# Two-tile scatter groups in the second layer of a graph network, 196 tiles for 200, and two key loads on the ACT queue

## The chip, the cores and the metric

The kernel runs on one core of one Trainium2 chip. The metric is device time in microseconds (us) of one execution; lower is better. A profiled execution gives the trace from which all rows below come.

## The reference

The network has 100,000 nodes with 128 features and 25,000 edges (`src`, `dst`, and 32 attributes each). `dst` is sorted, and denser at low nodes: it is 100,000 times the square of a uniform number. Layer 0 normalises the nodes, adds to each node the messages of its edges, and runs two dense layers with a batch norm over all nodes after each. Layer 1 is a graph convolution that reads nodes at `dst` and adds into nodes at `src`:

```python
h = relu(layernorm(x))
agg = segment_sum(h[src] + relu(edge_attr @ We + be), dst, num_segments=N)
z = (1 + epsilon) * h + agg
z = relu(batchnorm(z @ W1 + b1)); z = relu(batchnorm(z @ W2 + b2))
x = x + z
h = relu(layernorm(x))
norm = deg_inv_sqrt[src] * deg_inv_sqrt[dst]      # degrees are counted on src
agg = segment_sum(norm[:, None] * h[dst], src, num_segments=N)
x = x + agg @ Wl.T + bl
```

## The kernel before

Edges lie in tiles of 128 (`P`), one edge on each partition. There are 196 tiles with edges; before, the lists are padded to 200 (`NTILE`), in 50 steps of four tiles (`NG`, `J`). Nodes run in 49 big blocks of 2048 in the first stage and in 98 blocks of 1024 (`NB`) afterwards. Five programs, one for each engine, are written out by hand in a fixed order and meet only through semaphores; SP issues nearly all plain DMAs, POOL all indirect ones. The stages, in order of time:

- **Norm and messages** (`layer_norm_and_messages`, to about 425 us). ACT applies the layer norm, SP stores the rows to a table in DRAM, POOL gathers `x[src]`, DVE makes the messages. The first 12 of 40 scatter groups (`PLACED`) get their duplicate sums here. The last store covers 106 partitions, the others 128.
- **Duplicate sums, degrees and scatter** (`scatter_and_first_pass`). A scatter is an indirect DMA that adds 128 rows into the table. It must not name a row twice, so a group of five tiles (`G1`) is cleaned first: DVE `compare` sets each tile's destinations against the group's *keys* (the same destinations, loaded as one row onto all partitions), PE `sums` adds up messages with the same destination, ACT `keep` copies the sums back, and `place` sends all but one of the equal edges to trash rows behind the table. Between them PE counts degrees (`counts`) from one-hot rows of DVE and step rows of ACT (`steps_c`). POOL scatters a group once its sums stand and the group before has landed. POOL's scatters of group 8 and later also wait until ACT has reported every store of the table (`n_landed`).
- **First pass**: 98 blocks, loaded once the scatter groups that touch them have landed, turned by PE, multiplied by W1. PE starts it after all 40 sums. **Second pass** and **third pass**: W2 twice, once for the statistics and once for the result; the third pass writes rows of 132 columns to `out`.
- **Layer 1** (in `third_pass_and_layer_1`). During the third pass POOL gathers `out[dst]`, four tiles a step, as blocks are reported landed. Afterwards each step k of four tiles runs through DVE `stats`, `invert` and `weigh`, ACT `root`, `relu` and a copy, PE `turn` and a product with Wl. Every two steps make one group of eight tiles (`G2`): DVE `compare` (eight comparisons of 128 to 1024 columns) and `place` (two small operations), PE `sums` (36 products of 128x128), ACT `keep`, and then POOL scatters the eight tiles. Before each of the groups 1 to 20 POOL gathers two tiles of inverse degrees that it left over (`LATE_TILES`), and before every group it waits until the group before has landed (`t_sent`).

## Time and profile before

| | us |
|---|---|
| median of 3 runs | 2003.53 (2001.22 to 2012.31) |
| the profiled execution | 2003.57 |
| its span in the trace | 2001.8 |
| PE busy in the span | 1449.5 (72%) |
| DVE busy | 1274.4 (64%) |
| ACT busy | 1193.0 (60%) |
| POOL busy | 1257.7 (63%) |
| layer-1 scatters on POOL (200) | 330.0 busy |

Between the span and the execution's time lie 1.8 us. No engine is busy throughout, since each stage has a limit of its own; a change in one stage has to be read from the waits of that stage. In the rows, a name before the arrow is written and the names after it are read; the number in square brackets is the idle time before the instruction and what ended it. The granted clock of PE is given as a share of 2.4 GHz.

### The profile page before, as it was taken

How to read it: one execution, taken by the hardware profiler on the slowest of the kernel's cores; microseconds unless marked ns; L12 is line 12 of the kernel's file. 1: busy time of each engine (PE TensorE's matmuls, PEld its weight loads, DVE VectorE, ACT ScalarE, POOL GpSimd, SP SyncE). 2: the span in 40 equal slices, each digit the busy share in tenths (PEclk: the TensorE clock that was granted, in tenths of full speed). 3: DMA queues.
4: the chain of work that ended last, by engine and by line, in shares of the span. 5: the costliest groups of instructions: out<-in, count | busy, mean ns of one | idle time of the engine just before them, and what ended most of it. 6: DMA issues, size and time to landing. Idle time of an engine off the chain costs nothing. (4 is left out here: it accounts for less than half of the span.)

```text
span 2001.8 us, 25920 instructions
## 1 busy us (share of the span) xinstructions
PE 1449.5 (72%) x7006; PEld 922.4 (46%) x7006; DVE 1274.4 (64%) x4175; ACT 1193.0 (60%) x1994; POOL 1257.7 (63%) x1024
## 2 busy tenths in 40 slices
PE   3655555529979999997999787777767889885020
PEld 1123233316659555553444344444436888885020
DVE  5989998936677444445777654454459999993000
ACT  3989898959962767675777565555554444441000
POOL 6676774526666666567771026566625888888876
PEclk9986666659999999998999898999987999997565
DMA  7999999943346999999665699999983444443333
GB/s 227 329 325 330 334 317 303 304 121 54 61 65 148 315 330 330 329 339 258 208 208 190 246 414 388 406 405 404 405 342 78 66 65 73 69 67 30 30 31 30
DMA packets 219804, 449.25 MB, mean 224 GB/s; under 512 B 70364, under 2 KB 122726, under 8 KB 213434
## 3 DMA queue, kind: packets, MB, share of 16 engines
q1 hardware_dynamic: 141156, 394.20, 54.3%
q0 software_dynamic: 76800, 53.41, 19.0%
q8 instruction: 47, 0.77, 0.2%
q14 instruction: 73, 0.60, 0.1%
q10 hardware_dynamic: 1728, 0.27, 0.1%
HBM read 279.81 MB, written 167.96 MB: 224 GB/s over the span
## 5 line engine op out<-in xcount | busy, mean ns | idle before, releaser
L192 POOL DMA_INDIRECT out_dram<-big,places x200 | 323.3, 1617 | 230.7 <-DMA out_dram<-big,places 128.5
L1194 POOL DMA_INDIRECT out_dram<-big,places x200 | 330.0, 1650 | 88.4 <-issue 71.1
L1178 POOL DMA_INDIRECT big<-out_dram,dst_i x200 | 203.6, 1018 | 255.5 <-SPq L1142 154.8
L1363 PE MATMUL psum<-work,w 128*128 128x512 f32 x392 | 205.7, 650 | 87.6 <-ACT work L1310 87.5
L480 POOL DMA_INDIRECT big<-in_x_dram,src_i x200 | 196.4, 982 | 85.5 <-issue 63.7
L592 ACT ACTIVATE big<-n_x,n_nm,n_rs 128x128 f32<-128x128 f32 x592 | 231.6, 482 | 27.5 <-issue 27.5
L705 POOL DMA_INDIRECT norm<-inv_sqrt_degree,src_i x200 | 198.2, 991 | 70.6 <-issue 62.8
L635 PE MATMUL psum<-WeB,g_eaT 128*128 128x512 f32 x100 | 92.3, 1022 | 153.8 <-ACT g_eaT L599 153.8
L1203 DVE TENSOR_SCALAR work<-work,cols 128x1024 f32<-128x1024 f32 x98 | 74.7, 762 | 185.4 <-ACT work L1318 185.4
L973 PE MATMUL psum<-work,w 128*128 128x512 f32 x392 | 184.4, 593 | 0.2 <-ACT work L1009 0.2
L1057 PE MATMUL psum<-work,w 128*128 128x512 f32 x392 | 171.4, 600 | 14.0 <-ACT work L1047 14.0
L1310 ACT ACTIVATE work<-work,bn_t,bn_s 128x1024 f32<-128x1024 f32 x66 | 81.8, 1239 | 151.5 <-DMA work<-y_feature_major 148.8
L663 DVE BATCH_NORM_STATS2 stat<-psum 128x512 f32 (+2 forms) x202 | 127.0, 672 | 50.3 <-PE psum L1057 50.3
L663 DVE BATCH_NORM_STATS2 stat<-work 128x6 f32<-128x512 f32 (+1 forms) x138 | 84.9, 659 | 102.5 <-ACT work L988 102.5
L1340 ACT ACTIVATE big<-psum 128x1024 f32<-128x1024 f32 x25 | 25.7, 1026 | 198.6 <-PE psum L1395 198.6
L1363 PEld LDWEIGHTS psum<-work,w 128*128 128x128 f32 x392 | 69.3, 197 | 153.8 <-issue 89.4
L997 ACT ACTIVATE rows<-big,work 128x512 f16<-128x512 f16 x200 | 124.5, 711 | 25.2 <-DVE work L855 23.6
L1374 PEld LDWEIGHTS psum<-ident,work 128*128 128x128 f32 x784 | 96.3, 150 | 70.4 <-DVE work L1203 40.2
L496 DVE BATCH_NORM_STATS2 n_st<-n_x 128x6 f32<-128x128 f32 x592 | 118.5, 277 | 12.3 <-DMA n_x<-in_x_dram 11.8
L242 PE MATMUL psum<-big,work 128*128 128x128 f32 x840 | 102.1, 284 | 33.2 <-DVE work L223 33.2
L1057 PEld LDWEIGHTS psum<-work,w 128*128 128x128 f32 x392 | 71.5, 191 | 113.8 <-issue 61.2
L1395 PE MATMUL psum<-big,work 128*128 128x128 f32 x648 | 79.7, 288 | 60.0 <-DVE big L1249 60.0
(182 smaller groups left out, 3141.0 us busy)
## 6 DMA issues: line engine op xcount, KB each, us to landing
work<-y_feature_major SPq DMA_DIRECT2D x132, 512.0 KB, 6.1
rows<-out_dram SPq DMA_DIRECT2D x98, 512.0 KB, 5.9
rows<-in_x_dram SPq DMA_DIRECT2D x98, 512.0 KB, 12.0
out_dram<-big SPq DMA_DIRECT2D x48, 1024.0 KB, 8.3
out_dram<-big SPq DMA_DIRECT2D x73, 528.0 KB, 14.1
n_x<-in_x_dram SPq DMA_DIRECT2D x74, 512.0 KB, 5.9
y_feature_major<-work SPq DMA_DIRECT2D x66, 512.0 KB, 4.9
out_dram<-rows SPq DMA_DIRECT2D x24, 528.0 KB, 8.3
```

The costliest lines, as they stand in the source:

```text
L192: pool.indirect_dma_start(out=table[:, :], out_offset=bass.IndirectOffsetOnAxis(ap=dest[:, t:t + 1], axis=0), in_=flat(msgs)[:, t * D:(t + ...
L480: pool.indirect_dma_start(out=msgs[:, g, j * D:(j + 1) * D], out_offset=None, in_=x[:, :], in_offset=bass.IndirectOffsetOnAxis(ap=src_i[:, ...
L496: dve.bn_stats(st[u][:, c, :], xb[u][:, c, :]).then_inc(n_st, 1)
L592: a = act.activation(hb[k % 2][:, c, :], xb[u][:, c, :], ACT.Relu, bias=nm[u][:, c:c + 1], scale=rs[u][:, c:c + 1])
L663: m = dve.bn_stats(kept(stat, n), part)
L705: pool.indirect_dma_start(out=flat(norm)[:, t:t + 1], out_offset=None, in_=dis_tab[:, :], in_offset=bass.IndirectOffsetOnAxis(ap=flat(src_ ...
L973: m = nc.tensor.matmul(psum[2 + k % 2][:, h * BANK:(h + 1) * BANK], w1[:, :], feats[k % 2][:, h * BANK:(h + 1) * BANK], start=True, stop=True)
L997: act.activation(step_c[t % (2 * G1)], iota_f[:, :], ACT.Sign, bias=half_f[1][:, t:t + 1], scale=-1.0).then_inc(a_step, 1)
L1057: m = nc.tensor.matmul(psum[u % 3][:, h * BANK:(h + 1) * BANK], w2[:, :], feats[u % 2][:, h * BANK:(h + 1) * BANK], start=True, stop=True)
L1178: pool.indirect_dma_start(out=edge_rows[:, g * J + j, :], out_offset=None, in_=out[:, :], in_offset=bass.IndirectOffsetOnAxis(ap=dst_i[:, ...
L1194: pool.indirect_dma_start(out=out[:, :], out_offset=bass.IndirectOffsetOnAxis(ap=dest[:, g * G2 + j:g * G2 + j + 1], axis=0), in_=edge_row ...
L1363: m = nc.tensor.matmul(psum[u % 2][:, h * BANK:(h + 1) * BANK], w2[:, :], feats[u % 2][:, h * BANK:(h + 1) * BANK], start=True, stop=True)
```

## The change

Three things change together.

**196 tiles.** The four padding tiles go everywhere (`LIVE`, `NL` = 49 steps). The last of the 40 layer-0 groups has one tile instead of five. All inverse degrees are now gathered in one piece after the layer-0 scatters, so that none are left for layer 1.

**Keys on the ACT queue.** The keys of the layer-0 groups 12 and 13 were issued by SP after all its stores. Now ACT issues them, after its last layer norm and before it waits for the last two stores. SP goes on with group 14.

**Layer 1 in pairs.** A scatter group is now a pair of tiles, 98 of them, and POOL waits for the pair two back. Two neighbouring pairs may thus be on their way at once, so no row may occur in both: each tile is compared with the later tile of its own pair, and then once more with the two tiles of the next pair. An edge whose row comes again is sent to trash, and its sum is added into the later edge by PE, which adds the finished sums of the pair before. The pair before must therefore have been kept (`t_pay`) before PE adds a pair. `order` replaces the constant `upto`. On SP, stores of the last third-pass blocks and the reports of landed blocks now alternate.

```diff
+    LIVE = -(-E // P)
+    NL = LIVE // J
...
+        def members(g):
+            return range(min(G1, LIVE - g * G1))
+
+        def compared(g):
+            return min(G1 * (g + 1), LIVE)
...
-            for j in range(G1):
+            for j in members(g):
...
-                    for k in range(NG):
+                    for k in range(NL):
                         load(k)
-                    for k in range(NG - RN, NBIG):
+                    for k in range(NL - RN, NBIG):
...
-                    landed(NBIG - 2)
-                    landed(NBIG - 1)
...
-                for g in range(PLACED, NS):
+                for g in range(PLACED + 2, NS):
...
-                gather_degrees(pool, EACH * (NS - FILL - 1), NTILE - LATE_TILES)
+                gather_degrees(pool, EACH * (NS - FILL - 1), LIVE)
...
+                act.wait_ge(g_msg, NL)
+                act.wait_ge(n_h, 2 * NBIG)
+                act.wait_ge(s_pay, PLACED)
+                for g in (PLACED, PLACED + 1):
+                    act.dma_start(keyT[g % 2][:, :], dst[G1 * P * g:G1 * P * (g + 1)].rearrange(
+                        "(a e) -> a e", a=1).broadcast_to((P, G1 * P))).then_inc(s_kin[g % 2], 16)
+                for k in (NBIG - 2, NBIG - 1):
+                    act.wait_ge(n_out[k % RN], 16 * (k // RN + 1))
+                    act.sem_inc(n_landed, 1)
...
-            tot_p = psum[3]
-            FIRST_LATE = NTILE - LATE_TILES
-            IN_TIME = NG - LATE_TILES // J
-            NM = NTILE // G2
-            MS = G2 // J
...
+            tot_p = [psum[3][:, v * BANK:v * BANK + 2 * D] for v in range(2)]
+            PAIR = 2
+            NW = LIVE // PAIR
+            AHEAD = J + PAIR
+            BLOCKS = 7
+            size = 2 * BLOCKS * P
+            same = [later(size) for v in range(2)] + [rows_all[:, v * size:(v + 1) * size] for v in range(2)]
+            keyT = [rows_all[:, 2 * size + v * AHEAD * P:2 * size + (v + 1) * AHEAD * P].bitcast(i32) for v in range(2)]
...
-                def keys(g):
-                    n = E - LASTM * G2 * P if g == LASTM else G2 * P
-                    wait(sp, t_same_, G2 * (g - 1))
-                    sp.dma_start(keyT[g % 2][:, 0:n], src[G2 * P * g:G2 * P * g + n].rearrange(
-                        "(a e) -> a e", a=1).broadcast_to((P, n))).then_inc(s_kin[g % 2], 16)
+                def keys(k):
+                    n = min(AHEAD * P, E - GE * k)
+                    if k > 1:
+                        sp.wait_ge(t_met, met(k - 2))
+                    sp.dma_start(keyT[k % 2][:, 0:n], src[GE * k:GE * k + n].rearrange(
+                        "(a e) -> a e", a=1).broadcast_to((P, n))).then_inc(s_kin[k % 2], 16)
...
                 for k in range(stored, NB):
                     store(k)
+                    while seen_landed < k - 3:
+                        landed(seen_landed)
+                        seen_landed += 1
                 keys(0)
+                keys(1)
...
-                for g in range(NM):
-                    pool.wait_ge(t_pay, g + 1)
-                    pool.wait_ge(t_dest, g + 1)
-                    if g:
-                        if EACH * g <= LATE_TILES:
-                            wait(pool, d_late, 16 * EACH * (g - 1))
-                            gather_degrees(pool, FIRST_LATE + EACH * (g - 1), FIRST_LATE + EACH * g)
-                        pool.wait_ge(t_sent[(g - 1) % 2], 16 * G2 * ((g - 1) // 2 + 1))
+                    pool.wait_ge(m_xs[v], 16 * J * ((NL - v + 1) // 2))
+
+                for w in range(NW):
+                    pool.wait_ge(t_pay, w + 1)
+                    pool.wait_ge(t_dest, w // 2 + 1)
+                    wait(pool, t_sent[w % 2], 16 * PAIR * (w // 2))
                     pool.sem_inc(pool_go, 1)
-                    for j in range(G2):
+                    for n in range(PAIR * w, PAIR * (w + 1)):
...
+                def compare(k):
+
+                    key = keyT[k % 2]
+                    dve.wait_ge(s_kin[k % 2], 16 * (NS // 2 + k // 2 + 1))
+                    wait(dve, t_tot, 2 * (k - len(same)) + 3)
+                    if k == NL - 1:
+                        dve.memset(key[:, E - k * GE:GE], PAD).then_inc(s_pad, 1)
                         dve.wait_ge(s_pad, 2)
-                    for j in range(G2):
-                        t = g * G2 + j
-                        dve.scalar_tensor_tensor(out=pairs(v, j, 0, j + 1), in0=keyT[g % 2][:, 0:(j + 1) * P], scalar=flat(src_k)[:, t:t + 1],
-                                                 in1=upto[:, (G2 - 1 - j) * P:G2 * P], op0=ALU.is_equal, op1=ALU.mult,
-                                                 accum_out=seen[:, t:t + 1]).then_inc(t_same_, 1)
-
-                def place(g):
-
-                    dve.wait_ge(t_same_, G2 * (g + 1))
-                    dve.scalar_tensor_tensor(out=tiles(hop, g), in0=tiles(seen, g), scalar=1.0, in1=tiles(gap, g),
+                    for j in range(J):
+                        n, first = PAIR - j % PAIR, BLOCKS * (j // PAIR) + PAIR * (j % PAIR)
+                        dve.scalar_tensor_tensor(out=block(k, first, n), in0=key[:, j * P:(j + n) * P], scalar=src_k[:, k, j:j + 1], in1=onward[:, 0:n * P],
+                                                 op0=ALU.is_equal, op1=ALU.mult, accum_out=seen[:, k * J + j:k * J + j + 1]).then_inc(t_same_, 1)
+                    dve.wait_ge(t_same_, J * (k + 1))
+                    dve.scalar_tensor_tensor(out=tiles(hop, k), in0=tiles(seen, k), scalar=1.0, in1=tiles(gap, k),
                                              op0=ALU.not_equal, op1=ALU.mult).then_inc(t_hop, 1)
-                    dve.wait_ge(t_hop, g + 1)
-                    dve.tensor_tensor(tiles(dest, g), tiles(hop, g), tiles(flat(src_k), g), ALU.add).then_inc(t_dest, 1)
-
-                dve.wait_ge(d_got, 16 * FIRST_LATE)
+                    dve.wait_ge(t_hop, 3 * k + 1)
+                    dve.tensor_tensor(tiles(hop, k), tiles(hop, k), src_k[:, k, :], ALU.add).then_inc(t_hop, 1)
+                    dve.wait_ge(t_hop, 3 * k + 2)
+                    if k == NL - 1:
+                        dve.memset(seen[:, LIVE - PAIR:LIVE], 0.0).then_inc(s_pad, 1)
+                        dve.wait_ge(s_pad, 3)
+                    for j in range(J if k < NL - 1 else PAIR):
+                        at = PAIR * (j // PAIR + 1)
+                        dve.scalar_tensor_tensor(out=block(k, BLOCKS * (j // PAIR) + 3 + PAIR * (j % PAIR), PAIR), in0=key[:, at * P:(at + PAIR) * P],
+                                                 scalar=hop[:, k * J + j:k * J + j + 1], in1=onward[:, P:(PAIR + 1) * P],
+                                                 op0=ALU.is_equal, op1=ALU.mult, accum_out=seen[:, k * J + j:k * J + j + 1]).then_inc(t_met, 1)
+                    dve.wait_ge(t_met, met(k))
+                    dve.scalar_tensor_tensor(out=tiles(seen, k), in0=tiles(seen, k), scalar=0.0, in1=tiles(gap, k),
+                                             op0=ALU.not_equal, op1=ALU.mult).then_inc(t_hop, 1)
+                    dve.wait_ge(t_hop, 3 * k + 3)
+                    dve.tensor_tensor(tiles(dest, k), tiles(seen, k), tiles(hop, k), ALU.add).then_inc(t_dest, 1)
...
+                    if k == 1:
+                        compare(1)
+                    if k and k + 1 < NL:
+                        compare(k + 1)
...
+                    if k >= 2:
+                        keep(2 * k - 3)
...
+                    if k:
+                        keep(2 * k - 2)
...
+                def sums(w):
+
+                    k, h = divmod(w, 2)
+                    first, tot = BLOCKS * h, tot_p[w % 2]
+                    own = [edge_rows[:, PAIR * w + n, 0:D] for n in range(PAIR)]
+                    pe.wait_ge(t_same_, J * (k + 1))
+                    pe.wait_ge(m_msg, k + 1)
+                    wait(pe, t_met, PAIR * w)
+                    wait(pe, t_pay, w)
+                    if w:
+                        before, g = divmod(w - 1, 2)
+                        carry = BLOCKS * g + 3
+                        sent = [edge_rows[:, PAIR * (w - 1) + n, 0:D] for n in range(PAIR)]
+                    for n in range(PAIR):
+                        part = tot[:, n * D:(n + 1) * D]
+                        for o in range(n + 1):
+                            m = nc.tensor.matmul(part, block(k, first + n + o), own[o], start=(o == 0), stop=(w == 0 and o == n))
+                        if w:
+                            for o in range(PAIR):
+                                m = nc.tensor.matmul(part, block(before, carry + PAIR * o + n), sent[o], start=False, stop=(o == PAIR - 1))
...
+                    if k:
+                        sums(2 * k - 2)
+                    if k + 1 < NL:
                         turn(k + 1)
-                    if k >= MS and k % MS == 0:
-                        sums(k // MS - 1)
-                sums(NM - 1)
+                    if k:
+                        sums(2 * k - 1)
+                for w in range(NW - 2, NW):
+                    sums(w)
```

Where the instructions stand is seen best on three engines. On DVE, in the middle of layer 1, one comparison of the kernel before covers eight tiles (`work`, `big` and `rows` are scratch memory, `places` holds counts and destinations, `src_k` the sources as numbers):

```order
L1267 SCALAR_TENSOR_TENSOR big,places<-rows,src_k,upto 128x128 [waits t_tot,s_kin0]
L1267 SCALAR_TENSOR_TENSOR big,places<-rows,src_k,upto 128x256
L1267 SCALAR_TENSOR_TENSOR big,places<-rows,src_k,upto 128x384
L1267 SCALAR_TENSOR_TENSOR big,places<-rows,src_k,upto 128x512
L1267 SCALAR_TENSOR_TENSOR big,places<-rows,src_k,upto 128x640
L1267 SCALAR_TENSOR_TENSOR big,places<-rows,src_k,upto 128x768
L1267 SCALAR_TENSOR_TENSOR big,places<-rows,src_k,upto 128x896
L1267 SCALAR_TENSOR_TENSOR big,places<-rows,src_k,upto 128x1024
L1274 SCALAR_TENSOR_TENSOR places<-places 128x8 [waits t_same_]
L1277 TENSOR_TENSOR places<-places,src_k 128x8 [waits t_hop]
```

In the changed kernel the comparison at the same place covers four tiles:

```order
L1283 SCALAR_TENSOR_TENSOR work,places<-rows,src_k,order 128x256 [waits t_tot,s_kin0]
L1283 SCALAR_TENSOR_TENSOR work,places<-rows,src_k,order 128x128
L1283 SCALAR_TENSOR_TENSOR work,places<-rows,src_k,order 128x256
L1283 SCALAR_TENSOR_TENSOR work,places<-rows,src_k,order 128x128
L1286 SCALAR_TENSOR_TENSOR places<-places 128x4 [waits t_same_]
L1289 TENSOR_TENSOR places<-places,src_k 128x4 [waits t_hop]
L1296 SCALAR_TENSOR_TENSOR work,places<-rows,places,order 128x256 [waits t_hop]
L1296 SCALAR_TENSOR_TENSOR work,places<-rows,places,order 128x256 x3
L1300 SCALAR_TENSOR_TENSOR places<-places 128x4 [waits t_met]
L1303 TENSOR_TENSOR places<-places 128x4 [waits t_hop]
```

Ten operations for eight tiles have become twelve for four, the wide comparisons are gone, and each small step waits for the one before. On POOL, in the layer-1 scatters (`norm` takes the inverse degrees), two groups of the kernel before read:

```order
L1194 DMA out_dram<-big,places 101152x132 [waits t_sent1]
L1194 DMA out_dram<-big,places 101152x132 x7
L705 DMA norm<-inv_sqrt_degree,src_i 128x1 [waits d_late,t_dest,t_pay]
L705 DMA norm<-inv_sqrt_degree,src_i 128x1
L1194 DMA out_dram<-big,places 101152x132 [waits t_sent0]
L1194 DMA out_dram<-big,places 101152x132 x7
```

and the end of the same list in the changed kernel reads:

```order
L1215 DMA out_dram<-big,places 101152x132 [waits t_sent0,t_pay,t_dest]
L1215 DMA out_dram<-big,places 101152x132
L1215 DMA out_dram<-big,places 101152x132 [waits t_sent1,t_pay,t_dest]
L1215 DMA out_dram<-big,places 101152x132
L1461 UNCONDITIONAL_BRANCH [waits t_sent1,t_sent0]
```

The gathers between groups are gone and a wait stands before every second scatter instead of every eighth. On ACT, at the end of the first stage (L604 and L619 are the same line, as are L997 and L1009), the kernel before has

```order
L592 ACTIVATE big<-n_x,n_nm,n_rs 128x128 [waits n_nm,n_out2]
L592 ACTIVATE big<-n_x,n_nm,n_rs 128x128 x15
L604 ACTIVATE g_ef<-psum 128x512 [waits g_msg,g_ef]
L997 ACTIVATE rows<-big,work 128x512 [waits n_out3,n_out0,a_half]
L997 ACTIVATE rows<-big,work 128x512 x9
```

and the changed kernel

```order
L607 ACTIVATE big<-n_x,n_nm,n_rs 128x128 [waits n_nm,n_out2]
L607 ACTIVATE big<-n_x,n_nm,n_rs 128x128 x15
L1015 DMA rows<-in_dst_dram 128x640 [waits s_pay,n_h,g_msg]
L1015 DMA rows<-in_dst_dram 128x640
L1009 ACTIVATE rows<-big,work 128x512 [waits n_out3,n_out0,a_half]
L1009 ACTIVATE rows<-big,work 128x512 x9
```

The two key loads stand ahead of the wait for the last stores (`n_out3`, `n_out0`), and the last features' activation (a padding step) is gone.

## Rows read from the trace of the kernel before

**Rows 1.** Page: span, and the layer-1 scatters' group (count, busy us, mean ns, idle).
```profile
span 2001.8 us, 25920 instructions
L1194 POOL DMA_INDIRECT out_dram<-big,places x200 | 330.0, 1650 | 88.4 <-issue 71.1
```
**Rows 2.** Chain of work that ended last, its end (start us, us, what).
```profile
1925.13 3.30 DMA out_dram<-big,places
1928.56 0.75 issue
...
1993.98 1.55 POOL out_dram L1194
```
**Rows 3.** Timeline of POOL in layer 1 (start us, us, instruction, idle before).
```profile
1535.29 1.92 POOL L1194 DMA_INDIRECT out_dram<-big,places  x1 [14.76 <-issue]
...
1626.59 1.26 POOL L705 DMA_INDIRECT norm<-inv_sqrt_degree,src_i  x1 [0.30 <-issue]
...
1630.01 2.02 POOL L1194 DMA_INDIRECT out_dram<-big,places  x1 [0.87 <-DMA out_dram<-big,places]
...
1831.52 1.55 POOL L1194 DMA_INDIRECT out_dram<-big,places  x1 [0.30 <-issue]
```
**Rows 4.** The line L1194: from a scatter's start to its landing.
```profile
DMA to landing us min/median/max: 3.2/3.4/6.0
```
**Rows 5.** Timeline of DVE in layer 1, one comparison and the steps after it.
```profile
1605.90 0.32 DVE L1267 SCALAR_TENSOR_TENSOR rows<-rows,src_k,upto 128x128 f32<-128x128 int32 x1
1606.15 0.48 DVE L1267 SCALAR_TENSOR_TENSOR rows<-rows,src_k,upto 128x256 f32<-128x256 int32 x1
...
1610.59 1.28 DVE L1267 SCALAR_TENSOR_TENSOR rows<-rows,src_k,upto 128x1024 f32<-128x1024 int32 x1
...
1612.19 0.17 DVE L1238 RECIPROCAL m_rs<-m_sd 128x4 f32<-128x4 f32 x1
...
1618.89 0.32 DVE L1267 SCALAR_TENSOR_TENSOR work<-big,src_k,upto 128x128 f32<-128x128 int32 x1
```
**Rows 6.** Timeline of PE: duplicate sums in layer 1, and after the wait at 425.
```profile
1614.79 8.20 PE L1395 MATMUL psum<-big 128*128 128x128 f32 x72
...
446.82 6.16 PE L242 MATMUL psum<-big,work 128*128 128x128 f32 x30 [20.39 <-DVE work L223]
```
**Rows 7.** Windows: busy PE, PEld, DVE, ACT, POOL; granted PE clock; DMA share; GB/s.
```profile
1600.00:1700.00 100.00, 88.58 (x749) 85.42 (x749) 92.70 (x342) 45.50 (x102) 82.97 (x53) 0.98 0.46 72
...
300.00:400.00 100.00, 58.36 (x180) 31.96 (x180) 93.04 (x450) 90.83 (x241) 50.90 (x33) 0.65 1.01 303
...
430.00:435.00 5.00, 0.00 (x0) 0.00 (x0) 0.00 (x0) 0.00 (x0) 0.00 (x0) 0.50 0.13 54
```
**Rows 8.** Timeline of POOL: the last 16 gathers of layer 1, first and last.
```profile
1497.88 0.94 POOL L1178 DMA_INDIRECT big<-out_dram,dst_i  x1 [21.58 <-SPq L1142]
...
1519.59 0.95 POOL L1178 DMA_INDIRECT big<-out_dram,dst_i  x1 [0.30 <-issue]
```
**Rows 9.** Timelines after the first stage: DVE, POOL, ACT and PE.
```profile
443.99 0.35 DVE L223 SCALAR_TENSOR_TENSOR work<-rows,dst_k,upto 128x128 f32<-128x128 int32 x1 [18.01 <-DMA rows<-in_dst_dram]
444.09 1.67 POOL L192 DMA_INDIRECT out_dram<-big,places  x1 [28.68 <-ACTq L584]
448.46 6.23 ACT L997 ACTIVATE rows<-big,work 128x512 f16<-128x512 f16 x10 [23.55 <-DVE work L855]
452.82 6.64 PE L932 MATMUL psum<-rows 128*128 128x512 f16 x30
```
**Rows 10.** The line L806 (layer-0 key loads): from issue to landing.
```profile
DMA to landing us min/median/max: 3.1/3.4/18.6
```
**Rows 11.** Timeline of ACT: the last of the 40 groups' duplicate sums kept.
```profile
646.84 0.80 ACT L249 ACTIVATE big<-psum,sign 128x640 f32<-128x640 f32 x1 [2.56 <-PE psum L242]
```
**Rows 12.** Near the first pass's end: scatter group 39 on POOL, one block's load.
```profile
884.92 1.62 POOL L192 DMA_INDIRECT out_dram<-big,places  x1 [1.45 <-DMA out_dram<-big,places]
...
897.77 0.33 SPq L824 DMA_DIRECT2D rows<-out_dram  x1
```

More of the change, by code:

```diff
@@ L201, in tiles @@
         def tiles(t, g):
[L202 removed]
+            return t[:, g * G1:compared(g)]
         def first_tiles(n):
@@ L925, in counts @@
                 def counts(g):
-                    for j in range(G1):
+                    for j in members(g):
                         t = G1 * g + j
@@ L1287, in vector_program @@
                 compare(0)
-                place(0)
-                for k in range(NG):
-                    if k + 1 < NG:
+                for k in range(NL):
+                    if k + 1 < NL:
                         invert(k + 1)
@@ L1344, in scalar_program @@
                 relu(0)
-                for k in range(NG):
+                for k in range(NL):
                     act.wait_ge(m_tp, k + 1)
```

156 lines of the change are left out of this document (66 added, 90 removed).

## Prediction

> **What bounds the kernel now.** I read the page's chain and its biggest groups first, then the timeline of each engine in the two stages that change, then windows for the granted clock. The end hangs on POOL: the chain runs down the layer-1 scatters to the last, which starts at 1993.98, and 7.8 us later the span is over [rows 1, 2]. POOL starts the first at 1535.29 and is never long idle after that [rows 3]. A scatter that nothing disturbs takes 1.55 us and 0.30 us pass before the next one: a pitch of 1.86 [rows 3]. The mean is 1.65 [rows 1], so 200 x 0.10 = 20 us lie above that. DVE explains it: it needs 1618.89 - 1605.90 = 13.0 us for eight tiles [rows 5], hence about 325 for 200, from 1497 to some 1822, and after it the scatters are quiet [rows 3]. POOL takes 18.9 us for eight, as six scatter groups start between 1535.29 and 1630.01, five periods in 94.7 us. By 1822 it has sent about 120. On these lie the 20 us: 0.167 each. So DVE and PE run ahead, and POOL sets the time. The second place is the one around 440: DVE sits 18.0 us waiting for the keys of group 12, and ACT 23.6 us behind it [rows 9]. Such a key load lands after 3.4 us as a rule, this one after 18.6 [rows 10]; the last store, on 106 partitions, is then moving 54 GB/s at a DMA share of 0.13 [rows 7].
>
> **Part one, layer 0: -9 us.** With keys sent by ACT about 424.5, DVE compares groups 12 and 13 while it now waits, and PE's 6.16 us of sums [rows 6] fall into the same wait. The next limit is the store itself: ACT's step rows follow its wait for the last stores, which POOL's row shows ended by 444.09 [rows 9]; if keys share the store's slow engines for a while it lands some 1.5 later. So ACT starts near 445.6 instead of 448.46, and PE's counts move from 452.82 by 2.9 (ACT's shift) to 6.2 (its sums): I take 4.0. The four padding tiles cost PE eight products at 6.64 / 30 = 0.22 us [rows 9], -1.8. Group 39 loses four of five tiles: PE's 2.56 and ACT's 0.80 [rows 11] shrink nearly to nothing, -3.3. Sum -4.0 - 1.8 - 3.3 = -9.1; ends 0 and -12. The first pass starts that much earlier, and what must be ready for it? Scatter group 39 starts at 884.92 after its predecessor landed, and the block that needs the predecessor is loaded at 897.77 [rows 12]: 12.9 us of room, which 9 fit into, not much more. POOL's wait of 28.7 us before it may scatter group 8 [rows 9] stays, since the store stays; its inverse-degree gathers that moved here, 36 of 1.26 + 0.30 us = 56 us at most, lie behind the layer-0 scatters, where POOL has no other work until the third pass.
>
> The rows show a transfer on two of the sixteen DMA engines (0.13 of them) and, behind it on SP's queue, a key that lands late [rows 7, 10]. The Trainium skill, "Trainium Kernel Development and Optimization", Key Constraints, speaks against this edit: whatever queue issues, the same 16 DMA engines do the work, and a second issuer saves only issue time. By it the key would land about 1.3 us earlier and no more, and the sum would be 1910, 2.7 above mine. The trace of before has no key on the ACT queue, so no row decides.
>
> **Part two, layer 1's start: -22 us.** POOL's last 16 gathers run from 1497.88, released by SP's report, to 1519.59, 1.43 apart [rows 8]. Four are padding and go; four more are released earlier since reports no longer stand behind all stores. Eight remain: 1497.88 + 8 x 1.43 = 1509.3, landed about 3 later, first scatter near 1513.5. It asks for one pair's sums instead of eight tiles' and their wide comparison, which is what the 14.76 us of idle before 1535.29 held [rows 3]. Pairs 2 to 4 then come at DVE's pace (step 1 makes two comparisons), so I count the POOL queue as full from 1537.2, with ten tiles sent.
>
> **Part three, the steady rate.** DVE per four tiles: first comparisons 2 x 0.25 + 2 x 0.41 (a 128-wide one is followed after 0.25; a 256-wide is 0.16 longer), second ones 4 x 0.41, four small steps of 0.17 to 0.2 and the accumulator reads, together 3.8; the other steps (1618.89 - 1612.19) / 2 = 3.35 [rows 5]. That is 7.15, against 6.5 before: DVE gets slower, and still beats POOL's 4 x 1.86 = 7.44. PE per four tiles has 40 passes: 28 for sums, 8 for the Wl product, 4 turns; at 8.20 us for 72 [rows 6] 4.6 us. No stall comes from carrying: a pair's sums need the pair before kept, and two pairs' PE and ACT work fits into one DVE step. POOL loses the two gathers per group, (1.26 + 0.30) x 40 = 62 us, and the waits of up to 0.87 beside them [rows 3]; the price of a satisfied wait is in the 0.30 already. The wait for the pair two back is satisfied: a scatter lands 3.4 us after its start, 6.0 at most [rows 4], and the last scatter of that pair starts 5.6 us before. Sum from 1537.2: 186 x 1.86 = 346, plus contention with DVE, which now works until about 1845, on some 150 scatters x 0.167 = 25: 1908.2. Last start 1906.3, plus 7.8 = 1914.1, less 9.1 = 1905.0. The execution takes 1.8 more than its span, and its 2003.57 is the median of the runs: **1907 us**. Bounds: contention 0 to 0.30 per scatter, 0 to 45 us, and layer 0 from 0 to -12 give 1879 to 1936.
>
> **Rivals.**
> *Shorter holds (chance 0.20).* If a scatter waits out the DVE comparison that it meets, the wait goes by squared lengths: eight widths from 0.32 to 1.28 give 6.0 / 2 / 13.0 = 0.23 us per meeting; now twelve of 0.48 and four of 0.32 in 14.3 us give 0.11. Contention halves, -13: 1894. For it: the gap closes when DVE ends; against: scatters beside DVE are often quiet. The Trainium skill, "SBUF — State Buffer", SBUF: two separate sides, states such a lock between GpSimd and a DVE instruction with two SBUF inputs, held for the whole instruction; the trace agrees as far as 1.65 against 1.55.
> *Keys don't overtake (0.10).* The change then does not do that part: 1910, inside my range.
> *PE's clock falls (0.13).* Layer 1 has 0.98 of 2.4 GHz with PE busy 88.6%; the message stage, at 58%, has 0.65, between the levels [rows 7]. PE would drop to 4.6 of 8 us. At 1.2 GHz, 6.16 us for 30 products [rows 6] is 0.205 a pass: 8.2 us per four tiles, just over POOL's 8.1, +5 to +10: 1917; with the round trips between pieces 8.9, about 1950. Against: a PE that is busy throughout would be granted more again.
> *Every pair re-arms (0.07).* When the chain shows POOL released by a landing, 0.75 us pass before the next start, not 0.30 [rows 2]. On 93 pairs that is 93 x 0.45 = 42: 1949. Against: before, satisfied waits cost 0.30.
> *The other side: two pairs are not deep enough (0.04).* If landings take L, a pair cannot start before the wait of two back: pitch (2.16 + L) / 2. It costs nothing until L = 5.8 (POOL's own 4.0), and makes the kernel slower than before when 93 pairs lose 97 us, pitch 5.0, L = 7.9; at 8.5 it is 2032. Against: 3.4 median with eight in flight, 6.0 at most [rows 4].
>
> **How the numbers follow.** My forecast has 0.46, the others as above. Shorter holds, keys and the first clock case lie within 1879 to 1936; to leave out no more than 2 in 10, since my own bounds are estimates too, the range goes on to the re-arming case: 1878 to 1950. 0.5% (10 us) is about what a measurement of this kernel can tell from no change. All cases but the last are over 50 us faster: faster 0.94, same 0.02 for mixtures, slower 0.04.
>
> **What would show it.** Right: the key wait of 18.0 us below 3; the first pass some 9 us earlier; the last gather near 1500; the first scatter near 1504; a DVE step of about 7.1 us; scatters about 2.0 apart until about 1835, then 1.86; nearly no POOL idle put down to landings. Wrong: a scatter gap of 0.75 at each pair; POOL idle put down to sums or keep (DVE or PE would set the pace); a window of layer 1 with a granted clock near 0.5 and PE busy throughout; landings above 6; DVE's step above 8.

## The result and the profile after

The changed kernel takes 1894.08 us (median of 4 runs, 1889.16 to 1897.83) against 2005.43 for the kernel before in the runs measured beside it: a ratio of 0.944, 95% interval 0.9403 to 0.9477, so 5.6% less. The forecast was 1907 us (1878 to 1950), faster. The profiled execution has a span of 1894.5 us, 107.3 shorter than the 2001.8 of before; where these lie is read from five events on POOL and PE. The page's span, and its group of the layer-1 scatters (count, busy us, mean ns, idle us), answer to [rows 1]:

```profile
span 1894.5 us, 25799 instructions
L1215 POOL DMA_INDIRECT out_dram<-big,places x196 | 311.5, 1589 | 70.0 <-issue 53.6
```

PE's timeline of the kernel before, first pass's first block and second pass's first products (start us, busy us, instruction, idle before):

```profile
647.69 1.97 PE L940 MATMUL psum<-ident,rows 128*128 128x128 f32 x16 [0.89 <-ACT big L249]
...
932.25 12.84 PE L1057 MATMUL psum<-work,w 128*128 128x512 f32 x24 [10.79 <-ACT work L1047]
```

The same two, and three blocks near the end of the first pass, in the changed kernel:

```profile
632.91 1.97 PE L952 MATMUL psum<-ident,rows 128*128 128x128 f32 x16 [0.92 <-ACT big L262]
...
866.02 1.09 PE L952 MATMUL psum<-ident,rows 128*128 128x128 f32 x8 [2.79 <-DMA rows<-out_dram]
...
871.77 1.09 PE L952 MATMUL psum<-ident,rows 128*128 128x128 f32 x8 [1.39 <-DMA rows<-out_dram]
...
881.83 1.09 PE L952 MATMUL psum<-ident,rows 128*128 128x128 f32 x8 [2.05 <-DMA rows<-out_dram]
...
927.98 12.53 PE L1078 MATMUL psum<-work,w 128*128 128x512 f32 x24 [10.79 <-ACT work L1068]
```

POOL's timeline of the changed kernel, from the last gather of layer 1 to the last scatter; it answers to [rows 2, 3, 8]:

```profile
1505.07 0.94 POOL L1203 DMA_INDIRECT big<-out_dram,dst_i  x1 [0.30 <-issue]
1510.32 1.60 POOL L1215 DMA_INDIRECT out_dram<-big,places  x1 [4.31 <-issue]
...
1521.27 1.55 POOL L1215 DMA_INDIRECT out_dram<-big,places  x1 [3.69 <-ACT big L1366]
...
1603.83 1.78 POOL L1215 DMA_INDIRECT out_dram<-big,places  x1 [0.30 <-issue]
...
1885.98 1.55 POOL L1215 DMA_INDIRECT out_dram<-big,places  x1 [0.30 <-issue]
```

| stretch, by the profiled executions | before, us | after, us | difference | forecast |
|---|---|---|---|---|
| start to the second pass's first product | 932.25 | 927.98 | -4.3 | -9.1 |
| from there to the first layer-1 scatter | 603.0 | 582.3 | -20.7 | -21.8 |
| first to last layer-1 scatter | 458.7 | 375.7 | -83.0 | -65.9 |
| last scatter's start to the end | 7.8 | 8.5 | +0.7 | 0 |
| span | 2001.8 | 1894.5 | -107.3 | -96.8 |

So the sum came out 10 us short: the term of layer 0 was too hopeful by 5 and the steady rate too careful by 17. PE's clock did not fall, which the windows show (columns as in [rows 7]: busy PE, PEld, DVE, ACT, POOL, then the granted clock): 1.00 with PE busy 70 of 100 us.

```profile
1600.00:1700.00 100.00, 69.57 (x565) 64.44 (x566) 93.82 (x468) 44.66 (x116) 83.31 (x53) 1.00 0.60 94
```

### The profile page after: what moved, and what is told of

The parts are those of the page before. It is cut to its first block, busy times and chain, and to the rows that moved or that the text cites. A ratio compares the mean times of both kernels' runs of the same rounds, so it can differ in the third digit from the quotient of the medians.

```text
span 1894.5 us, 25799 instructions
## 1 busy us (share of the span) xinstructions
PE 1390.2 (73%) x6517; PEld 854.3 (45%) x6517; DVE 1286.7 (68%) x4660; ACT 1193.8 (63%) x2054; POOL 1217.3 (64%) x1005
## 4 chain that ended last, share of the span: by engine, by line
DMA 26%; PE 18%; DVE 17%; POOL 8%; issue 6%; ACT 2%; SPq 1%; POOLq 0%; ACTq 0%; DVEq 0%
DMA out_dram<-big 9%; PE psum L1078 8%; DMA work<-y_feature_major 8%; DMA out_dram<-big,places 7%; POOL out_dram L203 6%; PE psum L944 4%; PE psum L254 3%; DVE m_st L1249 2%; DVE work L1296 2%; DVE rows L1296 2%; POOL out_dram L1215 2%; DVE work L1245 2%; DVE work L1283 2%; DVE rows L1283 2%; DVE m_mv L1253 1%
## 5 line engine op out<-in xcount | busy, mean ns | idle before, releaser
L203 POOL DMA_INDIRECT out_dram<-big,places x196 | 318.4, 1625 | 241.5 <-DMA out_dram<-big,places 149.5
L1215 POOL DMA_INDIRECT out_dram<-big,places x196 | 311.5, 1589 | 70.0 <-issue 53.6
L718 POOL DMA_INDIRECT norm<-inv_sqrt_degree,src_i x196 | 187.3, 956 | 68.2 <-issue 62.5
L1009 ACT ACTIVATE rows<-big,work 128x512 f16<-128x512 f16 x196 | 121.9, 716 | 20.7 <-DMA out_dram<-big 20.1
L952 PEld LDWEIGHTS psum<-ident,rows 128*128 128x128 f32 x784 | 88.1, 141 | 83.9 <-DMA rows<-out_dram 57.8
L1403 PEld LDWEIGHTS psum<-ident,work 128*128 128x128 f32 x784 | 92.4, 146 | 68.4 <-DVE work L1224 39.7
L1344 ACT ACTIVATE work<-psum,bn_t,bn_s 128x1024 f32<-128x1024 f32 x98 | 116.6, 1190 | 5.6 <-PE psum L1392 5.5
L952 PE MATMUL psum<-ident,rows 128*128 128x128 f32 x784 | 103.8, 276 | 20.3 <-DMA rows<-out_dram 19.2
```

The source lines that it names most:

```text
L203: pool.indirect_dma_start(out=table[:, :], out_offset=bass.IndirectOffsetOnAxis(ap=dest[:, t:t + 1], axis=0), in_=flat(msgs)[:, t * D:(t + ...
L718: pool.indirect_dma_start(out=flat(norm)[:, t:t + 1], out_offset=None, in_=dis_tab[:, :], in_offset=bass.IndirectOffsetOnAxis(ap=flat(src_ ...
L952: m = nc.tensor.transpose(psum[k % 2][:, c * P:(c + 1) * P], rows[k % B][:, c, :], ident[:, :])
L1009: act.activation(step_c[t % (2 * G1)], iota_f[:, :], ACT.Sign, bias=half_f[1][:, t:t + 1], scale=-1.0).then_inc(a_step, 1)
L1215: pool.indirect_dma_start(out=out[:, :], out_offset=bass.IndirectOffsetOnAxis(ap=dest[:, n:n + 1], axis=0), in_=edge_rows[:, n, :], in_off ...
```

## Experiments in layer 1

**The gathers alone.** The kernel before with `LATE_TILES = 0`:

```diff
-    LATE_TILES = 40
+    LATE_TILES = 0
```

> The kernel before, with the 40 inverse-degree gathers that stood between the layer-1 groups moved behind the layer-0 scatters; groups of eight, wide comparisons and one-deep waiting stay. Theory A (the gathers covered a wait for landings): 40 x 1.55 = 62 us of gathers go, but every group of eight then waits about 3.4 us for the group before and starts 0.75 later, 2.3 us over the plain pitch, 20 groups more: +46; the 0.5 us longer first scatter after each gather pair goes too, -7. About 1980 us, and the POOL idle that ends with a landing in layer 1 rises to about 60 us. Theory B (the 62 us of gathers come off whole): about 1940. In both the scatters that follow a scatter keep their mean excess of 0.11 us over 1.55 while DVE works, if wide comparisons make it.

Measured: 2005.91 us, ratio 0.9978 (0.9965 to 0.9990). Taking 40 gathers out of layer 1 brought 0.2%. From first to last scatter its profile has 455.9 us (1542.8 to 1998.7) against 458.7. The line's summary names what POOL waits for (us, times):

```profile
L1194 POOL DMA_INDIRECT out_dram<-big,places x200: 1552/1553/2565, 1542.8 to 1998.7; - x100
its engine sat idle before it (us, times) until:
  DMA out_dram<-big,places: 73.9, 24
  issue: 67.8, 176
```

All 24 later groups now wait for a landing. Beyond the plain 0.30 us between scatters the gaps add up to 67.5 us over the 200 scatters, where before they came to 14.0, 9.4 of which belonged to the last four groups, without gathers. So 53.5 us of landings took the place of 56.6 us of gathers. Theory A is right in kind, but its gain of some 23 us was too much: the gathers had taken 56.6 us, not 62, a wait cost 2.8, not 2.3, and the excess in the scatters' own duration did not shrink, 19.7 us against 19.4. Theory B falls. What carries the change is therefore the depth: taking the gathers away pays only where a pair no longer waits for the one just before it.

**Depth one.** The changed kernel, each pair waiting for its predecessor:

```diff
-                    wait(pool, t_sent[w % 2], 16 * PAIR * (w // 2))
+                    wait(pool, t_sent[(w - 1) % 2], 16 * PAIR * ((w + 1) // 2))
```

> The changed kernel, each pair waiting for the pair just before it instead of the one two back. In the run without late gathers a group that really waited started its first scatter 4.25 us after the last one of the group before, instead of 1.86. So a pair would take 1.86 + 4.25 = 6.1 us, 98 pairs 598 instead of 376: about 2115 us. Rival (POOL's layer 1 is bound by something other than landings, so that the depth buys little): under 1950.

Measured: 2146.97 us, ratio 1.0703 (1.0670 to 1.0737): slower than the kernel before, and 253 us slower than with depth two. After DVE has ended, a pair takes what was expected, 6.0 us; the timeline of POOL shows it:

```profile
1950.28 1.55 POOL L1215 DMA_INDIRECT out_dram<-big,places  x1 [2.63 <-DMA out_dram<-big,places]
1952.13 1.55 POOL L1215 DMA_INDIRECT out_dram<-big,places  x1 [0.30 <-issue]
1956.22 1.55 POOL L1215 DMA_INDIRECT out_dram<-big,places  x1 [2.54 <-DMA out_dram<-big,places]
...
1702.43 1.55 POOL L1215 DMA_INDIRECT out_dram<-big,places  x1 [2.98 <-DMA out_dram<-big,places]
1704.29 1.55 POOL L1215 DMA_INDIRECT out_dram<-big,places  x1 [0.30 <-issue]
1709.83 1.75 POOL L1215 DMA_INDIRECT out_dram<-big,places  x1 [3.98 <-DMA out_dram<-big,places]
```

Beside DVE's steps it takes about 7 (1702.43 to 1709.83), which is where the other 30 us are. The key loads fall there; that they stretch the landings was not tried. With depth two the wait two back cost nothing, and the two-pairs-too-shallow rival of the prediction did not come: landings stayed at 3.5 us in the median and 5.3 at most.

**Narrow comparisons alone.** The kernel before, each comparison cut into pieces of at most 256 columns, with one reduction per group that adds the pieces' counts:

```diff
-                        dve.scalar_tensor_tensor(out=pairs(v, j, 0, j + 1), in0=keyT[g % 2][:, 0:(j + 1) * P], ...
+                        for c in range(0, j + 1, WIDE):
+                            n = min(WIDE, j + 1 - c)
+                            dve.scalar_tensor_tensor(out=pairs(v, j, c, c + n), in0=keyT[g % 2][:, c * P:(c + n) * P], ...
...
+                    dve.tensor_reduce(tiles(seen, g), part[:, :].rearrange("p (j c) -> p j c", c=SPLIT), mybir.AxisListType.X, ALU.add)
```

> The kernel before, with each layer-1 comparison cut into pieces of at most 256 columns (20 for 8 per group, and one small reduction that adds the counts); gathers and groups of eight stay. Theory H (a scatter waits out the DVE instruction it meets, so short instructions cost less): the 106 scatters that follow a scatter while DVE works lose most of their 11.3 us of excess (0.11 each, to 0.04): -5 to -8 us, about 1997. Theory G (the gathers between the groups make scatters long, width does not matter): excess stays at 0.11, time within 0.3% of the kernel before. DVE's group of eight gets longer by some 2 to 3 us, to about 15.5, still under POOL's 18.9.

Measured: 2002.17 us, ratio 0.9957 (0.9942 to 0.9971), 6.9 us less than the median of before beside it, 2009.08. Its scatters' group on the page:

```profile
L1198 POOL DMA_INDIRECT out_dram<-big,places x200 | 321.4, 1607 | 94.3 <-issue 80.3
```

The mean fell from 1650 [rows 1] to 1607 ns although DVE's work per group rose from 13.0 to 14.9 us. Over 1.553 us the scatters beside DVE lose 0.074 us each, against 0.154 before; those behind a scatter 0.060 against 0.105. That is theory H, though not down to its 0.04; theory G, with 0.11 unchanged, falls. Read singly, the long scatters of the kernel before say why. DVE's timeline and POOL's:

```profile
1621.57 1.01 DVE L1267 SCALAR_TENSOR_TENSOR work<-big,src_k,upto 128x768 f32<-128x768 int32 x1
1622.51 1.15 DVE L1267 SCALAR_TENSOR_TENSOR work<-big,src_k,upto 128x896 f32<-128x896 int32 x1
1623.58 1.28 DVE L1267 SCALAR_TENSOR_TENSOR work<-big,src_k,upto 128x1024 f32<-128x1024 int32 x1
```

```profile
1609.81 2.34 POOL L1194 DMA_INDIRECT out_dram<-big,places  x1 [0.30 <-issue]
...
1621.89 2.11 POOL L1194 DMA_INDIRECT out_dram<-big,places  x1 [0.31 <-issue]
...
1624.31 1.98 POOL L1194 DMA_INDIRECT out_dram<-big,places  x1 [0.30 <-issue]
```

The scatter of 1621.89 starts in the 768-wide comparison, whose successor begins at 1622.51, 0.62 later; it lasts 0.56 longer than 1.55. The one of 1609.81 is 0.78 before the start of the next comparison at 1610.59 [rows 5] and 0.79 longer. That of 1624.31 starts 0.55 before its comparison ends and is 0.43 longer. So a scatter that starts well inside such an instruction waits out what is left of it. In the changed kernel the same holds with short instructions: the scatter of 1603.83 above, 0.28 before DVE's next comparison, is 0.23 longer.

```profile
1604.11 0.35 DVE L1283 SCALAR_TENSOR_TENSOR rows<-rows,src_k,order 128x128 f32<-128x128 int32 x1
```

The comparisons are not alone in it. In the changed kernel 18 scatters start while DVE is in the subtraction of `stats` (L1245, 512 columns, both inputs in SBUF, 0.68 us) and are 2.8 us longer together; the 14 that start in the product of `weigh` (L1268, as long, but with one input in PSUM) are 0.02 longer.

**DVE beside scatters, measured by itself.** In the changed kernel DVE is idle under the last 50 us of scatters. Two kernels put idle work there, into scratch memory:

```diff
...
+                for count, n, two in ((15, AHEAD, True), (24, AHEAD, False), (36, PAIR, True)):
...
+                            dve.scalar_tensor_tensor(out=work[:, at:at + n * P], in0=keyT[0][:, 0:n * P], scalar=src_k[:, 0, 0:1], in1=onward[:, 0:n * P],
...
+                            dve.tensor_scalar(work[:, at:at + n * P], onward[:, 0:n * P], cols[:, 6:7], None, ALU.add).then_inc(t_idle, 1)
```

> The changed kernel; after its last step DVE, otherwise idle, runs three blocks of idle work beside the last scatters: 15 comparisons of 768 columns with two SBUF inputs (about 1.0 us each), 24 additions of 768 columns with one SBUF input (about 0.6), 36 comparisons of 256 columns with two SBUF inputs (about 0.45). Theory H (a scatter is held by a DVE instruction with two SBUF inputs, for what is left of it): excess over 1.55 us of 0.2 to 0.5 per scatter in the first block, under 0.02 in the second, 0.05 to 0.15 in the third; the time grows by 3 to 6 us. Rival (any busy DVE slows scatters alike): about the same excess in all three. Second rival (DVE does nothing to scatters; in layer 1 something else that stops with DVE does, PE or ACT traffic): no excess in any.

Measured: 1908.23 us, one run. POOL's timeline, of the first block (from 1840.2), the second (from 1854.2) and the third (1869.0 to 1883.3), and DVE's of the third:

```profile
1840.42 2.22 POOL L1216 DMA_INDIRECT out_dram<-big,places  x1 [0.30 <-issue]
...
1863.39 1.55 POOL L1216 DMA_INDIRECT out_dram<-big,places  x1 [0.30 <-issue]
...
1870.83 1.64 POOL L1216 DMA_INDIRECT out_dram<-big,places  x1 [0.30 <-issue]
1872.77 11.97 POOL L1216 DMA_INDIRECT out_dram<-big,places  x1 [0.30 <-issue]
1885.04 1.55 POOL L1216 DMA_INDIRECT out_dram<-big,places  x1 [0.30 <-issue]
...
1868.98 14.33 DVE L1334 SCALAR_TENSOR_TENSOR work<-rows,src_k,order 128x256 f32<-128x256 int32 x36
```

One SBUF input costs nothing (all scatters of the second block are at 1.55), so a merely busy DVE is not the cause. Wide comparisons with two cost one scatter 0.67, and the next six nothing, as two of them (2 x 0.93 us) last as long as a scatter's pitch and the scatters had fallen into step, each starting 0.04 us before a comparison does. The third block was a surprise: one scatter lasted until 1.4 us after the whole block's end. A second probe asked what made it:

```diff
...
+                for count, n, counts in ((30, PAIR, True), (36, PAIR, False), (50, 1, False)):
...
+                                                 **({"accum_out": seen[:, i:i + 1]} if counts else {})).then_inc(t_idle, 1)
```

> The changed kernel with three blocks of idle DVE work after its last step, all with two SBUF inputs: 30 comparisons of 256 columns that also write a count (as the kernel's own do), 36 of 256 without a count, 50 of 128 without. In the first probe a scatter among 36 such without a count lasted 11.97 us, to 1.5 us past their end, while 768-wide ones cost one scatter 0.67 and the next six nothing. Theory H1 (a scatter is held only to the end of the instruction it meets, and the 11.97 was an accident): no scatter above 2.1 us in any block. Theory H2 (a scatter that comes while comparisons follow one another without a gap can be held to the end of their row; the count's read makes the gap): one scatter of over 8 us in the second and in the third block each, none in the first. Theory H3 (the row holds with or without counts): one such in every block.

Measured: 1924.97 us, one run. POOL's timeline, with the count from 1841.8 and without it from 1854.0 to 1881.4, and DVE's of the stretch without:

```profile
1848.07 1.73 POOL L1216 DMA_INDIRECT out_dram<-big,places  x1 [0.30 <-issue]
...
1858.17 24.70 POOL L1216 DMA_INDIRECT out_dram<-big,places  x1 [0.30 <-issue]
1883.17 1.55 POOL L1216 DMA_INDIRECT out_dram<-big,places  x1 [0.30 <-issue]
...
1853.98 27.46 DVE L1333 SCALAR_TENSOR_TENSOR work<-rows,src_k,order 128x256 f32<-128x256 int32 x86
```

With counts, as in the kernel, 256-wide comparisons cost a scatter about 0.17 each and no more. Without them two scatters lost 0.18 and 0.13, and the third was held through both later blocks together. That is theory H2 but for one point: the blocks without a gap joined into one row, so one scatter took it all. That it is the count's read that lets a scatter in was not shown: the row of 768 columns had no count either and let six pass unheld.

The Trainium skill, "SBUF — State Buffer", SBUF: two separate sides, gives the rule: between a GpSimd instruction that reads SBUF and a DVE instruction with two SBUF inputs the one that starts first holds a shared port for its whole instruction. The rows agree, single scatter by single scatter and with the one-input block; that a row of instructions can hold it as if they were one goes beyond the rule.

**Reports behind the stores.** The changed kernel without the alternation on SP:

```diff
                 for k in range(stored, NB):
                     store(k)
-                    while seen_landed < k - 3:
-                        landed(seen_landed)
-                        seen_landed += 1
```

> The changed kernel, with SP reporting landed blocks only after all stores of the third pass again. If the last but one step's four gathers were released by the alternating order, they come four times 1.4 us later together with the last step's: first layer-1 scatter 4 to 6 us later, 1897 to 1900. Rival (the gathers wait for the stores themselves, not for the report's place in SP's queue): within 1.5 us of the changed kernel.

Measured: 1893.73 us, ratio 0.9447 (0.9425 to 0.9469), no difference from the changed kernel's 0.944. In its profile POOL does the last 12 gathers in one piece from 1490.55, and the first scatter comes 585.0 us after the second pass's start at 924.40, against 582.3: 2.6 later, which is below what these runs can tell, as the six other profiles with the alternation have 581.9 to 585.1. The expected 4 to 6 us are not there: in the changed kernel four of the 12 gathers do come early, at 1486.16, but the last eight are released at 1495.48 only.

## Experiments in layer 0

**Keys on SP again.** The changed kernel without its second part:

```diff
-                for g in range(PLACED + 2, NS):
+                for g in range(PLACED, NS):
...
-                for g in (PLACED, PLACED + 1):
-                    act.dma_start(keyT[g % 2][:, :], dst[G1 * P * g:G1 * P * (g + 1)].rearrange(
...
```

> The changed kernel, with the keys of layer-0 groups 12 and 13 issued by SP again, behind its last store. Theory S (the layer-0 scatters on POOL, which start when the last store lands, bound the end of the first pass): PE's first pass starts 5 to 8 us later than in the changed kernel (about 640) but ends within 2 us of the same time (917): 1894 to 1897. Theory P (the prediction's: PE's start carries through to the end): 1900 to 1904.

Measured: 1893.32 us, ratio 0.9417 (0.9399 to 0.9436): the keys' queue is worth nothing that can be measured. PE's timeline in it:

```profile
639.84 1.97 PE L952 MATMUL psum<-ident,rows 128*128 128x128 f32 x16 [0.92 <-ACT big L262]
...
929.34 12.13 PE L1075 MATMUL psum<-work,w 128*128 128x512 f32 x24 [10.79 <-ACT work L1065]
```

The first pass starts 6.9 us later than in the changed kernel and the second 1.4 later; in the five profiles with the same layer 0 as the changed kernel the second pass starts between 924.4 and 930.9, so the 1.4 are nothing. The lead that the keys give is lost on the way, as theory S says: late blocks wait for scatter groups, and POOL starts those when the last store has landed, on whatever queue the keys lie.

**The store split.** The changed kernel, its last store in two pieces:

```diff
-                        lo = SEEN_BIG if k == NBIG - 1 else 0
-                        sp.dma_start(big_rows(table, k, lo), hb[k % 2][lo:P]...
+                        for lo, hi in ((SEEN_BIG, SEEN_BIG + 96), (SEEN_BIG + 96, P)) if k == NBIG - 1 else ((0, P),):
+                            sp.dma_start(big_rows(table, k, lo, hi), hb[k % 2][lo:hi]...
...
```

> The changed kernel, with the last store of the table, 106 partitions in one transfer, cut into one of 96 and one of 10 partitions. Theory S: the transfer no longer runs on two DMA engines only and lands within 6 us instead of about 18; POOL's wait of 27 us before group 8 shrinks to about 12, its layer-0 scatters and ACT's step rows start 10 to 14 us earlier, and the first pass ends 6 to 12 us earlier: 1882 to 1888. Rival (the loads of the first pass, not the scatters, bound its end, or the store is slow for another reason than its partitions): 1892 to 1896.

Measured: 1881.09 us, ratio 0.9352 (0.9332 to 0.9372), 12.2 us less than the kernel with keys on SP beside it and the lowest median here. POOL, PE in both passes, and the window in which the store runs:

```profile
432.18 1.55 POOL L203 DMA_INDIRECT out_dram<-big,places  x1 [16.36 <-ACTq L1019]
...
628.81 1.97 PE L952 MATMUL psum<-ident,rows 128*128 128x128 f32 x16 [0.92 <-ACT big L262]
...
914.70 13.17 PE L1078 MATMUL psum<-work,w 128*128 128x512 f32 x24 [10.80 <-ACT work L1068]
...
425.00:430.00 5.00, 0.40 (x1) 0.11 (x1) 0.07 (x1) 0.00 (x0) 0.00 (x0) 0.50 0.90 226
```

In the stretch from 425 to 430 the DMA share is 0.90 with 226 GB/s, where the kernel before was at 0.13 with 54 GB/s from 430 on [rows 7]. POOL starts 8.5 us earlier than in the changed kernel, PE's first pass only 4.1, but the second pass 13.3: the end follows the scatters, not PE's start. Theory S again, with an open end: from POOL's first scatter behind the store to group 39 it is 440.5 us here and 454.7 in the changed kernel, so the scatters did not only start earlier, and what shortened them was not tried.

**The split store in the kernel before, and with keys on SP.** The same edit on the kernel before; and on the changed kernel together with the keys' return to SP:

> The kernel before, with its last store cut into one of 96 and one of 10 partitions. Theory S (the store on two DMA engines held up both the keys and the scatters, and the scatters bound the end of the first pass): the wait of 18 us for keys falls below 5, POOL's 28.7 to about 13 to 17, the first pass ends about 10 to 13 us earlier and the kernel takes 0.5% to 0.7% less than before. Rival (the keys' place in SP's queue mattered by itself, or the end is bound elsewhere): less than 0.2%.

> The changed kernel with the split store, and with the keys of groups 12 and 13 on SP again. Theory S says that the keys' queue never mattered at the end: as fast as the split store alone, 1879 to 1884. Rival (with the store short, the keys behind it are what is late, as ACT's step rows then wait for the comparison and not for the store): 2 to 5 us slower than the split store alone.

Measured: 1993.93 us, ratio 0.9946 (0.9926 to 0.9966), and 1884.05 us, ratio 0.9371 (0.9347 to 0.9395). In the first, POOL's wait falls from 28.7 [rows 9] to 14.7 us and the keys' from 18.0 to 5.0, on SP, and the second pass starts at 921.37 instead of 932.25:

```profile
430.43 1.55 POOL L192 DMA_INDIRECT out_dram<-big,places  x1 [14.68 <-ACTq L584]
431.39 0.35 DVE L223 SCALAR_TENSOR_TENSOR work<-rows,dst_k,upto 128x128 f32<-128x128 int32 x1 [5.01 <-DMA rows<-in_dst_dram]
```

In the second, the interval overlaps that of the split store alone (0.9332 to 0.9372), so with the store short as well the keys' queue is not seen in the time. The rows agree: with keys on ACT it is 7.5 us from the short store's issue to POOL's next scatter and with keys on SP 5.6, while DVE waits 5.9 and 6.1 us for the keys. One cause, the store, lay behind both waits of [rows 9].

## Why the prediction came out as it did

- **What bounds the kernel** was read rightly: POOL's scatters before and after. The 20 us above the plain pitch lie in the scatters' duration, 18.6 of them beside DVE, as it read them. It missed that the four groups without gathers also waited 9.4 us for landings, which its term for the removed waits (up to 0.87 each) left out. That entered no sum, since the new layer 1 was built up from its own pitch.
- **Layer 0, -9.** Measured -15 at the first pass's start (647.69 to 632.91) and -4.3 behind it. Two steps failed. The first took the store's landing of before, 444.1, as fixed but for the share of the keys. That share was right: from its issue to POOL's next scatter the store took 20.9 us instead of 19.6. But it was issued earlier, at the end of ACT's last layer norm, which came at 419.7 instead of 424.4, so ACT's step rows began at 439.87 and not at 445.6. How much of this the padding makes is open: in the seven other kernels with the changed first stage that layer norm ends between 419.3 and 424.7, in the three others with the old one between 424.8 and 427.4. And the wait for keys fell from 18.0 to 6.3, not below 3. The last layer norm before, then in the changed kernel, and the latter's rows that answer to [rows 9]:

```profile
418.18 6.25 ACT L592 ACTIVATE big<-n_x,n_nm,n_rs 128x128 f32<-128x128 f32 x16
...
413.49 6.25 ACT L607 ACTIVATE big<-n_x,n_nm,n_rs 128x128 f32<-128x128 f32 x16
...
426.43 0.35 DVE L234 SCALAR_TENSOR_TENSOR work<-rows,dst_k,order 128x128 f32<-128x128 int32 x1 [6.29 <-DMA rows<-in_dst_dram]
439.87 9.29 ACT L1009 ACTIVATE rows<-big,work 128x512 f16<-128x512 f16 x15 [20.12 <-DMA out_dram<-big]
440.69 1.55 POOL L203 DMA_INDIRECT out_dram<-big,places  x1 [27.22 <-ACTq L1019]
...
895.36 1.62 POOL L203 DMA_INDIRECT out_dram<-big,places  x1 [4.33 <-DMA out_dram<-big,places]
```

  The second step is the check that 12.9 us of room [rows 12] would hold the lead. It took the scatters' times as fixed. But scatter group 39 began at 895.36 instead of 884.92 although POOL had started 3.4 us earlier, and PE waited for blocks from 866 on. From POOL's first scatter behind the store to group 39 it is 454.7 us, and 450.0 to 454.1 in the four other profiles with this layer 0, against 440.8 before and 441.1 and 449.5 in the two others with the old one. That the loads of the first pass, which come earlier, are what slows the scatters fits this but was not tried by itself. A room read between two chains of the kernel before is no room when the change makes one of them slower.
- **The keys** did overtake: DVE compared at 426.43, some 6 us after ACT began to issue them at 419.8, while the store moved on until about 439.8. By the Trainium skill, "Trainium Kernel Development and Optimization", Key Constraints, a second issuer saves only issue time; the rows differ, since the keys landed while the store in front was still under way; on SP's queue they had waited for it. In the time it brought nothing all the same, for the reason above.
- **Layer 1's start, -22**: -20.7, right in size. Its part on earlier reports was not confirmed by the run without them.
- **The steady rate.** DVE's step was forecast at 7.15 us and is 6.98, PE's stays below it, no pair waits long for sums or landings, 7.2 us in all, half of it at the start. The rows, first comparison of two successive steps:

```profile
1645.32 0.45 DVE L1283 SCALAR_TENSOR_TENSOR work<-rows,src_k,order 128x256 f32<-128x256 int32 x1
...
1652.30 0.45 DVE L1283 SCALAR_TENSOR_TENSOR rows<-rows,src_k,order 128x256 f32<-128x256 int32 x1
```

  The mis-sized term is contention: 25 us were put on 150 scatters, 0.167 each; measured are 7.0 us on 170, 0.041. That term carried over a price from wide comparisons to narrow ones. These 18 us less, 2 us more in the other gaps (7.2 in place of the 5.1 allowed) and 1.4 less in the plain pitch (1.853 for 1.86) are the 17 us by which the stretch came out shorter than forecast. The rival of shorter holds, given 0.20, named the mechanism. That it also named the time, 1894, is luck: it halved contention, which fell to about a quarter, and its layer 0 was 5 us too hopeful.

  Its ratio of 0.48 is what the narrow comparisons in the kernel before show (0.074 to 0.154). That the changed kernel is at 0.27 has to do with when scatters start. Of its 99 scatters that start in a comparison or in the subtraction of L1245, 30 do so in the first 0.1 us of that instruction, and they are 0.5 us longer together although 10.5 us of these instructions were left to run; in the kernel before it is one of 59. The run with the split store repeats it: 23 of 92, 0.1 us longer with 7.3 us left. In these two kernels a scatter that starts almost with the DVE instruction is thus hardly held.

  By the two timelines the 83.0 us of this stretch are 56.6 for the gathers with their gaps, 12.3 for shorter holds, 7.4 for the four padding tiles (four times 1.85) and 6.8 for other waits. Beyond the runs above these parts were not tried one by one; the 196 tiles, above all, were not run alone.
- **Clock and re-arming**: neither came. The clock stood at 1.00 with PE 70% busy, above the 0.98 of before; satisfied waits cost 0.30.

## What to carry to other kernels

Where one engine's DMAs wait for landings, small work between them is free, and taking it away brings nothing until the wait is made deeper: here 56.6 us of gathers became 53.5 us of waits, and only pairs with two in flight turned them into time. Before moving a transfer to another queue, look at the one in front of it: splitting a store of 106 partitions into 96 and 10 was worth 0.5% to 0.7%, where the other queue was worth nothing. A price measured beside one kind of instruction doesn't carry to another length, and a slack between two chains has to be checked against what the change does to both.

## What was not expected of the hardware

An indirect DMA's issue on POOL was held for 11.97 and for 24.70 us, to 1.4 us past the end of a row of DVE comparisons of 256 and 128 columns with two SBUF inputs and no count between them; 30 of 256 columns with a count between cost 0.17 us per scatter, and 15 of 768 columns without count 0.67 us once. Why the 768-wide row lets scatters in and the narrow one doesn't is open. With DVE done, a scatter that truly waited for a landing started 4.1 to 4.3 us after the last one, by a landing of 3.3 us; beside DVE's steps it was up to 6.5 in the run without late gathers.
